# A transformer layer on eight cores: batch 1's K, Q and V tiles placed in other steps

### What is the reference?

```python
q, k, v = (split_heads(x @ w + b) for w, b in ((wq, bq), (wk, bk), (wv, bv)))   # 8 heads of 48
scores = einsum('bhqd,bhkd->bhqk', q, k) * 48 ** -0.5 + adj[:, None]
ctx = einsum('bhij,bhjd->bhid', softmax(scores), v)
x1 = rmsnorm(x + ctx @ wo + bo)
ff = silu(x1 @ w1 + b1) @ w2 + b2                                              # 384 -> 1536 -> 384
out = layernorm(x + rmsnorm(x1 + ff))       # x is (16, 512, 384), float32
```

### What does the change do?

The entries of batch 1's projection tiles in SPREAD are changed as in the table, and Q 0 and V 2, whose thirds lay in two steps, now lie in one; nothing else is edited. The banks, the counts of the semaphores and the loads of the biases `bo`, `alpha1` and `gamma1` behind the last V tile follow from the table.

| tile of batch 1 | K0 | Q0 | V0 | K1 | Q1 | K2 | V1 | Q2 | V2 | V3 |
|---|---|---|---|---|---|---|---|---|---|---|
| steps before | 5 | 5, 7 | 3 | 9 | 11 | 13 | 7 | 17 | 9, 11 | 15 |
| steps after | 3 | 5 | 7 | 9 | 11 | 13 | 15 | 17 | 17 | 18 |

```diff
-          ("V", 0, 1): (3, 3, 3), ("K", 0, 1): (5, 5, 5), ("Q", 0, 1): (5, 7, 7), ("N", 0, 0): (5,), ("C", 2, 0): (7,),
-          ("V", 1, 1): (7, 7, 7), ("K", 1, 1): (9, 9, 9), ("V", 2, 1): (9, 11, 11), ("N", 1, 0): (9,), ("C", 3, 0): (11,),
-          ("Q", 1, 1): (11, 11, 11), ("G", 0, 0): (13,), ("K", 2, 1): (13, 13, 13), ("N", 2, 0): (13,), ("G", 1, 0): (15,),
-          ("C", 0, 1): (15,), ("V", 3, 1): (15, 15, 15), ("Q", 2, 1): (17, 17, 17), ("N", 3, 0): (17,), ("C", 1, 1): (18,),
+          ("K", 0, 1): (3, 3, 3), ("Q", 0, 1): (5, 5, 5), ("N", 0, 0): (5,), ("C", 2, 0): (7,), ("V", 0, 1): (7, 7, 7),
+          ("K", 1, 1): (9, 9, 9), ("N", 1, 0): (9,), ("C", 3, 0): (11,), ("Q", 1, 1): (11, 11, 11), ("G", 0, 0): (13,),
+          ("K", 2, 1): (13, 13, 13), ("N", 2, 0): (13,), ("G", 1, 0): (15,), ("C", 0, 1): (15,), ("V", 1, 1): (15, 15, 15),
+          ("Q", 2, 1): (17, 17, 17), ("N", 3, 0): (17,), ("V", 2, 1): (17, 17, 17), ("C", 1, 1): (18,), ("V", 3, 1): (18, 18, 18),
```

### What did one profiled run look like?

How to read it: one execution, slowest core, us unless ns; L and a number is a source line. 1 busy time by engine, 2 the same in 40 slices (tenths; PEclk the granted TensorE clock), 3 DMA queues, 4 the chain that set the end, 5 groups by cost and what they waited for, 6 DMA issues and landing times. The chain is left out here.

```text
span 257.0 us, 3699 instructions; the slowest of 8 cores (254.1 to 257.0 us)
## 1 busy us (share of the span) xinstructions
PE 244.9 (95%) x1297; PEld 183.5 (71%) x1297; DVE 189.6 (74%) x409; ACT 120.7 (47%) x232; POOL 76.3 (30%) x94
## 2 busy tenths in 40 slices
PE   7999999999999999999699999999999999999990
PEld 7867746665555664576255678899999878899990
DVE  5388697778868989989976599868257678527554
ACT  4454487546374657477497663541011144331111
POOL 3000354701010126053831490017453330057000
PEclk9999999999999999999999999999999999999996
DMA  5989520041332373201126044503400005000100
GB/s 133 275 234 295 117 36 4 8 135 24 89 102 60 99 130 87 71 10 55 61 65 184 0 124 125 153 0 85 101 0 31 33 32 153 0 3 0 61 31 31
DMA packets 14274, 20.79 MB, mean 81 GB/s; under 512 B 1454, under 2 KB 10160, under 8 KB 14256
## 3 DMA queue, kind: packets, MB, share of 16 engines
q1 hardware_dynamic: 13628, 18.39, 25.9%
q0 software_dynamic: 624, 2.17, 3.8%
q10 hardware_dynamic: 4, 0.00, 0.0%
HBM read 17.38 MB, written 1.57 MB: 74 GB/s over the span
## 5 line engine op out<-in xcount | busy, mean ns | idle before, releaser
L656 ACT ACTIVATE probs<-probs 128x512 f32<-128x512 f32 x64 | 38.5, 629 | 31.9 <-DVE probs L798 31.6
L788 DVE CUSTOM_DVE_ANT_0 score_ps<-score_ps,adj_q 128x512 f32<-128x512 f32 x64 | 42.9, 711 | 10.7 <-PE score_ps L1030 10.5
L798 DVE TENSOR_TENSOR probs<-score_ps,adj_k 128x512 f32<-128x512 f32 x64 | 41.0, 681 | 1.9 <-PE score_ps L1030 1.9
L1044 PE MATMUL ctx_ps<-probs,values 128*64 128x512 f32 x128 | 31.0, 605 | 0.0
L1030 PE MATMUL score_ps<-q_parts,k_parts 49*128 49x512 f32 x192 | 29.1, 407 | 1.5 <-ACT q_parts L633 1.0
L475 POOL TENSOR_TENSOR values<-values,gamma_b 128x384 f32<-128x384 f32 x8 | 8.2, 1019 | 70.5 <-ACT values L622 70.5
L1030 PEld LDWEIGHTS score_ps<-q_parts,k_parts 49*128 49x128 f32 x192 | 16.7, 185 | 8.2 <-DVE probs L798 5.5
L1096 PE MATMUL fill_ps<-w2h,acth 128*128 128x384 f32 x60 | 20.1, 335 | 0.0
L1096 PE MATMUL fill_ps<-w2h,actl 128*128 128x384 f32 x60 | 20.1, 334 | 0.0
L1096 PE MATMUL fill_ps<-w2l,acth 128*128 128x384 f32 x60 | 20.0, 334 | 0.0
L938 PE MATMUL score_ps<-xTh,w1h 128*128 128x512 f32 x48 | 19.1, 399 | 0.4 <-ACT act_f L674 0.4
(11 more groups left out here) (166 smaller groups left out, 534.6 us busy)
## 6 DMA issues: line engine op xcount, KB each, us to landing
raw_ff<-in_L_gnn_w_dram SPq DMA_DIRECT2D x12, 384.0 KB, 3.2
adj_q<-in_adj_dram SPq DMA_DIRECT2D x8, 256.0 KB, 5.5
adj_k<-in_adjT_dram SPq DMA_DIRECT2D x8, 256.0 KB, 7.9
x_in<-in_xT_dram SPq DMA_DIRECT2D x6, 256.0 KB, 8.5
x_res<-in_x_dram POOLq DMA_DIRECT2D x2, 768.0 KB, 6.1
x_res<-in_x_dram SPq DMA_DIRECT2D x2, 768.0 KB, 5.6
out_dram<-h_rows SPq DMA_DIRECT2D x8, 192.0 KB, 1.9
k_parts<-k_parts SPq DMA_DIRECT2D x10, 60.0 KB
```

The lines of the kernel that those rows point to most:

```text
L656: act.activation(probs[:, slot, h, :], probs[:, slot, h, :], ACT.Exp).then_inc(exp_done, 1)
L788: dve.tensor_tensor_reduce(out=score_ps[u % 2][h][:], in0=score_ps[u % 2][h][:], in1=adj_q[:, i, :], scale=-1.0, scalar=BIG, op0=ALU.add, ...
L798: dve.tensor_tensor(probs[:, x_no % PROB_SLOTS, h, :], score_ps[u % 2][h][:], adj_k[:, i, :], ALU.add)\
L1044: last = pe.matmul(ctx_ps[HALF * h:HALF * (h + 1), :], values[:, b, kc, HEADS[pair][h], :], probs[:, x_no % PROB_SLOTS, h, :], start=(kc = ...
```

### How long did it take before?

| | |
|---|---|
| median of 2 runs | 259.14 us (258.56 to 259.72) |
| the profiled execution | 258.83 us |
| its span on the slowest core | 257.0 us (254.1 to 257.0 over the cores) |
| TensorE matmuls busy | 244.9 us (95%) |
| VectorE busy | 189.6 us (74%) |
| ScalarE busy | 120.7 us (47%) |
| GpSimd busy | 76.3 us (30%) |

### What did the forecast say?

TensorE was taken as the limit in odd steps, with room in even ones. 259.1 us plus 3.5 us for the stop less 0.8 us for the filled hole gave 261.8 us, between 259.3 and 264.6 us.

### Did it help?

The kernel now needs 3.8% more time.

The changed kernel takes 268.89 us (267.69 to 269.08, 11 runs) against 259.23 us: ratio 1.0377, 95% interval 1.035 to 1.0403, slower by 9.7 us. The span of the slowest core went from 257.0 us to 266.8 us. TensorE's busy time rose from 244.9 to 249.7 us with the same 1297 matmuls, a first sign that some ran slower.

A forecast was written before the change was run, and what follows sets the result against it.

The forecast's parts named there:

- The place of the loss: Step 3: ScalarE waits at batch 1's K tile until the slot rows' copies end, about 49.0 us; VectorE and TensorE wait behind.
- I put 3.5 us on the path: From step 3: VectorE stands 3.5 us, until 49.7 us; all counted as loss, since VectorE has little slack in following steps.
- In step 18 it fills the 0.81 us hole: -0.8 us: Step 18: a late V tile fills TensorE's 0.81 us wait for VectorE's bias addition, a gain of 0.8 us.
- a V tile cost 0.75 + 0.69 + 0.70 = 2.14 us: TensorE's time for one V tile, 2.14 us; in an odd step only moved, in step 18 filling the hole.
- The way to "not slower": TensorE's odd steps, even at nine matmuls, let VectorE regain the whole stop before step 15; only the filled hole stays: 258.3 us.
- The high side: Step 19: the late V tile may also hold up the slot transposes and the bias loads behind it, 2 us more.

### Why was the prediction wrong?

**Main cause.** The forecast was 261.8 us and the kernel took 268.89 us. It is 9.7 us slower than before because K 0 of batch 1, moved from step 5 to step 3, makes ScalarE wait up to 7.8 us for the slot rows' DMA copies, which are only issued in step 5; VectorE and then TensorE (4.7 us) stand behind it, and TensorE's clock falls to half. Giving those copies a semaphore of their own, with all tiles at their new steps, brought the kernel to 259.55 us against 259.52 us before. Swapping K 0 with V 0 alone gave 268.91 us.

**The place of the loss was right.** The prediction named the wait of ScalarE for the slot rows' copies with the K tile of step 3, and the order ScalarE, VectorE, TensorE behind it; the trace shows that chain (7.8, 5.7 and 4.7 us of standing).

**The step that failed: "I put 3.5 us on the path".** It was too small by more than half. Steps 3 to 8 take 17.4 us on all cores without the wait and 23.1 to 25.8 us with it, so the stop costs 5.7 to 8.4 us, 8.1 us on the slowest core. The 3.5 us were VectorE's wait alone, for copies that land at 49.0 us, and that part was about right: with the `x_res` load out of the way, step 5 took 7.0 to 7.5 us instead of the 3.9 us without the wait, 3.1 to 3.6 us more. Three terms were missing from the sum:
- The copies were put at 49.0 us from where their traffic had ended before. V 0's leaving step 3 also freed GpSimd, which then issued the 768 KB load of `x_res` at 44.45 us instead of 49.18 us, right ahead of the copies; they let ScalarE go at 51.65 us. With that load moved to step 7, behind V 0, the kernel took 266.86 us, 2.0 us less.
- A TensorE idle for 4.7 us lost its clock: 0.50 granted for some 6.8 us, eight context products in 3.68 us instead of 1.94 us, step 6 in 4.9 to 6.3 us instead of 3.0 us. With 4.6 us of idle-time matmuls in the hole the kernel took 265.79 us, 3.1 us less, at a granted clock of 1.00 there; 1.9 us of this are seen in steps 3 to 8.
- Behind step 27 the clock fell a second time, on 7 cores against 2 before; on the slowest core that end part took 137.4 us against 135.7 us.

**"In step 18 it fills the 0.81 us hole: -0.8 us" failed too.** There was no hole to fill. The 0.81 us stand on a row of TensorE's weight loads (PEld), which run beside the matmuls. The matmuls had no idle time there, and from step 3 to step 26 they waited for only 0.4 us in all: the products of step 16 end where the scores of step 17 start, and in step 18 of the kernel before TensorE was busy for 3.39 of 3.39 us (kernel before, slowest core; the last line gives step 18 as a stretch: its ends, its length, then the busy time of the matmuls and of the weight loads):

```profile
87.25 0.51 PE L1030 MATMUL score_ps<-k_parts,q_parts 49*128 49x512 f32 x2
...
88.47 1.94 PE L1044 MATMUL ctx_ps<-probs,values 128*64 128x512 f32 x8
90.33 0.50 PE L1030 MATMUL score_ps<-k_parts,q_parts 49*128 49x512 f32 x2
...
94.21:97.60 3.39, 3.39 (x22) 1.48 (x22) 3.24 (x9) 1.15 (x2) 0.00 (x0) 1.00 0.65 86
```

Nor does a V tile cost 0.75 + 0.69 + 0.70 = 2.14 us: these rows overlap, and from the start of the tile's matmuls at 85.49 us to the next scores at 87.25 us are 1.76 us. In the changed order without the wait, steps 3 to 17 fell from 51.6 to 48.3 us with two tiles less, and steps 17 and 18 rose by 1.6 and 1.7 us with one more each: about 1.65 us per tile wherever it stands. So the reordering as such brought nothing, and steps 3 to 26 take 82.6 us either way. Only with K 0, Q 0 and V 0 back at their old steps and the other V tiles late did it cost something: step 7 lost a V tile (1.7 us), TensorE then waited 1.0 us in step 8 for VectorE's maxima, and that step took 4.2 us instead of 3.0 us.

**The way to "not slower".** It rested on VectorE winning the stop back before step 15. It did not: steps 8 to 17 take 30.9 us with the stop and 30.9 us without it.

**The high side.** It named the slot transposes of step 19 and the bias loads. Steps 19 to 26 take 23.7 us before and after, so neither cost anything.

**Open.** The idle gaps of TensorE around step 27 look the same before and after (a wait of 1.54 us against 1.56 us ahead of the same matmuls), yet the clock fell on two cores in one kernel and on seven in the other. That filling the gap holds the clock is shown; what decides on which cores an unfilled gap brings it down is not.

### What carries over to other kernels?

Before a tile is moved earlier, list every wait of its readers, and for a counting semaphore everything that is counted in it: a count shared with transfers that the reader does not need turns a harmless wait into a stop as soon as the order changes. Ask too what the engine that loses work will issue earlier, and price an idle stretch of TensorE with the half clock that may follow it. Before an idle time is counted as room for matmuls, see whether it stands on a matmul row or on a weight load, and take a tile's cost from start to start, as the rows overlap.

### Not expected of the hardware

- A small SBUF copy (24 KB) let its waiter go 2.4 to 2.5 us after its issue on all eight cores with the DMA engines little loaded, and 2.8 to 4.2 us after it beside a 768 KB load from HBM (up to 403 GB/s).
- TensorE's clock fell after an idle stretch of 2.94 us as well as after 4.68 us, and in the end part after gaps of 1.5 us and 1.0 us that lay close together; eight extra matmuls in the first of these took the fall away on all cores.
- The kernel before showed this last fall on two cores and not on the other six, with the times of steps 3 to 26 equal to 0.1 us on all of them. In the kernel in which all eight cores had it, the part from step 26 took 136.7 to 138.6 us, and with the gap filled 134.8 to 134.9 us on seven cores.
